# First one-hots ahead of the table's last copies, and one unit's low part on GpSimd with held-back maxima

## The diff under test

The pairs 0 and 1 are put ahead of `table_hi(2, 1)` on ScalarE. VectorE no longer forms unit 13's low part; GpSimd does, half by half, behind its penalties of the windows 38 and 47, and each half waits for a dot (25 and 41). VectorE holds back the maxima of the windows 25 to 29 and 41 to 45 and does them in one go behind the dots of 30 and 46.

```diff
+HELD = 5
+POOL_TURN = {38: 25, 47: 41}
@@ gpsimd, window loop, after the penalty of window w
+                if w in POOL_TURN:
+                    j = sorted(POOL_TURN).index(w)
+                    pool.wait_ge(hi_ready[1], 12 + j + 1)
+                    pool.wait_ge(dot_done, HEAD + POOL_TURN[w] + 1)
+                    nc.gpsimd.tensor_tensor(half(wlo, 1, j), half(raw, 1, j), half(whi, 1, j).bitcast(F32),
+                                            ALU.subtract).then_inc(lo_ready[1], 1)
@@ scalar: the loop's body becomes window_columns(i)
             hi(0, 6)
-            table_hi(2, 1)
+            for i in range(2):
+                window_columns(i)
+            table_hi(2, 1)
+            for i in range(2, WN // 2):
+                window_columns(i)
@@ vector, window loop
+            held = [w + k for w in POOL_TURN.values() for k in range(HELD)]
+            at, due = {}, 0
             for w in range(WN):
+                if w in POOL_TURN.values():
+                    while due < w:
+                        window_peak(due, at[due])
+                        due += 1
                 dot(HEAD + w, 2 + 2 * (w % 3))
-                if w == 24:
-                    lo(1, 6)
-                if w:
-                    window_peak(w - 1, at)
+                if w not in held:
+                    while due < w:
+                        window_peak(due, at[due])
+                        due += 1
                 if w % REGS == 0:
                     columns = block_columns(w // REGS)
-                at = columns[w % REGS]
-            window_peak(WN - 1, at)
+                at[w] = columns[w % REGS]
+            window_peak(WN - 1, at[WN - 1])
```

More of the change, by code:

```diff
@@ L703, in _, with window_columns @@
             hi(0, 6)
-            table_hi(2, 1)
-            act.wait_ge(consts, 23)
-            for i in range(WN // 2):
+            def window_columns(i):
                 act.wait_ge(bcast_done, i + 1)
@@ L723, in _ @@
                                      ACT.Relu, bias=1.0, scale=-1.0).then_inc(hot_kept, 1)
+            act.wait_ge(consts, 23)
+            for i in range(2):
[3 more added lines that the diff above has]
+                window_columns(i)
                 if i == 4:
```

## What the kernel has to compute

```python
feat = jnp.concatenate([n_f[edge_src], n_f[edge_dst]], axis=1)
e_f = relu(feat @ W + b)              # W_hh for edges 0..127, W_oo for the next 640, W_ho for the rest of 8192
logit = (e_f @ W_a + b_a)[:, 0]
m = segment_max(logit, edge_dst)      # maximum over the edges that end in a node
alpha = softmax of logit over the edges with the same edge_dst
z_f = segment_sum(alpha[:, None] * n_f[edge_src], edge_dst)
x = x + relu([n_f, z_f] @ W_n + b_n)  # W_hn for nodes 0..63, W_on for the others; then the second network
```

## Baseline

| | us |
|---|---|
| median of three runs | 744.98 (744.09 to 745.87) |
| the profiled execution, whole | 744.87 |
| its span in the profile | 743.1 |
| PE busy in the span | 703.3 (95%) |
| DVE busy | 506.3 (68%) |
| ACT busy | 383.8 (52%) |
| POOL busy | 221.6 (30%) |

### One profiled run, no edit

One profiled execution on the slowest core, in us unless ns is written; L12 is line 12 of the kernel. 1 busy time (PEld: TensorE's weight loads), 2 busy tenths in 40 slices (PEclk: granted clock), 3 DMA queues, 4 the chain that ended last, 5 costly groups with the idle time before them and its releaser, 6 DMA issues.

```text
span 743.1 us, 9608 instructions
## 1 busy us (share of the span) xinstructions
PE 703.3 (95%) x3313; PEld 553.4 (74%) x3313; DVE 506.3 (68%) x699; ACT 383.8 (52%) x502; POOL 221.6 (30%) x332
## 2 busy tenths in 40 slices
PE   3999998997979999999998999999999999999998
PEld 3877776785646656587777888888888888888886
DVE  5898689397999999848787446544456454465443
ACT  3764989656846553927563424534335434345340
POOL 3282568798898825600500000000000000000000
PEclk9999999999999999999999999999999999999999
DMA  8785322423000003606645564445664546654411
GB/s 313 275 335 191 150 101 71 169 113 114 2 0 1 1 1 141 234 35 249 204 170 203 193 227 162 176 153 186 226 214 132 187 148 221 226 171 168 168 58 58
DMA packets 50060, 114.22 MB, mean 154 GB/s; under 512 B 2246, under 2 KB 35398, under 8 KB 44907
## 3 DMA queue, kind: packets, MB, share of 16 engines
q1 hardware_dynamic: 49418, 112.95, 42.6%
q0 software_dynamic: 160, 0.66, 0.2%
q10 hardware_dynamic: 448, 0.20, 0.1%
HBM read 112.74 MB, written 1.05 MB: 153 GB/s over the span
## 4 chain that ended last, share of the span: by engine, by line
PE 63%; POOL 14%; DVE 7%; ACT 7%; issue 5%; DMA 2%; DVEq 0%; SPq 0%; ACTq 0%
PE ps L1333 18%; PE ps L1335 18%; PE ps L1334 18%; POOL peak L545 5%; POOL oh_src L547 5%; POOL pen L550 5%; PE ps L1303 3%; DVE wlo L826 2%; ACT whi L597 2%; ACT oh_dst L739 2%; ACT chunk_col L655 1%; PE ps L1569 1%; PE ps L1662 1%; PE ps L1324 1%; ACT chunk_gap L650 1%
## 5 line engine op out<-in xcount | busy, mean ns | idle before, releaser
L826 DVE TENSOR_TENSOR wlo<-raw,whi 128x2048 fp32r<-128x2048 f32 x101 | 228.8, 2289 | 64.3 <-ACT whi L597 63.5
L597 ACT ACTIVATE whi<-raw 128x2048 fp32r<-128x2048 f32 x104 | 196.0, 1911 | 88.1 <-PE ps L1335 67.0
L1333 PE MATMUL ps<-whi,nT 128*128 128x512 f32 x392 | 157.6, 402 | 0.2 <-ACT act_g L782 0.2
L1335 PE MATMUL ps<-wlo,nT 128*128 128x512 f32 x392 | 153.6, 392 | 0.0
L1334 PE MATMUL ps<-whi,nT 128*128 128x512 f32 x392 | 153.4, 391 | 0.0
L1018 DVE SCALAR_TENSOR_TENSOR ps<-ps,xt 128x1024 f32<-128x1024 f32 x80 | 97.7, 1221 | 5.5 <-PE ps L1359 4.4
L1333 PE MATMUL ps<-whi,gT_hi 128*128 128x512 f32 x240 | 93.5, 390 | 1.8 <-issue 1.8
L1335 PE MATMUL ps<-wlo,gT_hi 128*128 128x512 f32 x240 | 93.4, 389 | 0.0
L1334 PE MATMUL ps<-whi,gT_lo 128*128 128x512 f32 x240 | 93.4, 389 | 0.0
L1267 DVE TENSOR_TENSOR gw<-act_g,route 128x512 f32<-128x512 f32 x32 | 20.7, 688 | 105.1 <-ACT act_g L790 105.1
L1333 PEld LDWEIGHTS ps<-whi,nT 128*128 128x128 f32 x392 | 74.0, 189 | 18.7 <-issue 3.6
(11 more groups left out here) (269 smaller groups left out, 937.7 us busy)
## 6 DMA issues: line engine op xcount, KB each, us to landing
raw<-n_L_ffn_values_down_dram SPq DMA_DIRECT2D x16, 2048.0 KB, 8.3
raw<-in_L_ffn_values_up_dram SPq DMA_DIRECT2D x16, 2048.0 KB, 7.4
raw<-in_L_gnn_W_hh_dram SPq DMA_DIRECT2D x8, 1024.0 KB, 9.5
raw<-in_L_gnn_W_oo_dram SPq DMA_DIRECT2D x8, 1024.0 KB, 5.6
raw<-in_L_gnn_W_ho_dram SPq DMA_DIRECT2D x8, 1024.0 KB, 4.8
raw<-in_L_gnn_W_hn_dram SPq DMA_DIRECT2D x8, 1024.0 KB, 4.8
raw<-in_L_gnn_W_on_dram SPq DMA_DIRECT2D x8, 1024.0 KB, 5.6
xt<-in_x_dram SPq DMA_DIRECT2D x4, 512.0 KB, 7.3
```

Of the source, the lines that this page charges most:

```text
L597: nc.scalar.activation(half(whi, s, j, down), half(raw, s, j, down), ACT.Copy)\
L826: nc.vector.tensor_tensor(half(wlo, s, j, down), half(raw, s, j, down), half(whi, s, j, down).bitcast(F32), ALU.subtract)\
L1333: nc.tensor.matmul(o, a_hi, b_hi, start=start, stop=False)
L1335: return nc.tensor.matmul(o, a_hi, b_lo, start=False, stop=stop)
```

## Expected

VectorE was taken to set the loop's pace, with the loop's start set by other waits. One-hots -2.9, subtractions -4.4 and flush +3.2 summed to -4.1 us, giving a median of 740.9 us, range 739.1 to 743.3.

## On the chip

Run time went down by 0.59%.

The changed kernel takes **740.9 us** (median of 7 runs, 739.22 to 741.98); the kernel before took 744.9 beside it (7 runs). The medians are 4.0 us apart; the ratio of the two sets of runs is 0.9941, 95% interval 0.9928 to 0.9954, which makes it 4.4 us faster, between 3.4 and 5.4. The forecast was 740.9, in a range of 739.1 to 743.3.

What follows compares the result with a forecast made beforehand.

Steps and rivals of the forecast that it cites:

- The one-hots: Loop start: two pairs fit ScalarE's idle time ahead of the table's copies, bringing dot 1 2.9 us sooner.
- The full clock that I chose over the slow one: First gathers: full speed, dot 1 2.9 us sooner; slow-clock rival 1.7 sooner, 742.1 us, chance 0.22.
- The subtractions: Loop: VectorE loses both of unit 13's subtractions, -4.4 us; GpSimd takes 4.58 us for each half.
- dots at no cost: GpSimd's turns: VectorE's dots go on beneath its subtraction and lose nothing; upper bound 4.58 us each half.
- The rival in which the dots stop: GpSimd's turns: its subtraction stops VectorE's dots, two times 4.58 us; +5.1, 750.0 us, chance 0.06.
- The flush: Held maxima: ten that directly follow another cost 0.32 us more each, +3.2 us.
- Cheap flush: Held maxima: rival in which ten cost 0.8 instead of 3.2 us; gain 6.5, 738.5 us, chance 0.11.
- GpSimd: Loop's end: GpSimd's 18 us of lead shrink to 1.0 us, no loss but no room.
- The lock: Flushed maxima beside GpSimd's small instructions: forecast added nothing; by the skill's rule some 2 us more on ten.
- the 742.9 us: Total if each flushed maximum lost on average half a 0.44 us GpSimd one-hot, some 2 us on ten.
- The sum: Loop's last maximum: -2.9 - 4.4 + 3.2 = -4.1 us, passing through whole to 740.9 us; chance 0.46.

Runs made afterwards that it cites:

- e8: Changed kernel with maxima 24 and 40 behind dots 25 and 41, and PE's first 16 window registers read before the wait for the table's last pieces: 738.75 us, 0.9921.
- e3: Changed kernel with no maximum held back, each following the next dot as before: 744.64 us, ratio 0.9996 to the kernel before.
- e5: Changed kernel with GpSimd's second turn waiting for dot 48 instead of 41, maxima 48 to 52 held: 748.73 us, ratio 1.0049 to the kernel before.
- e1: Kernel before with only the first two pairs of one-hots put ahead of the table's last copies: 741.57 us, ratio 0.9954.
- e4: Kernel before with the maxima held back as in the changed kernel, VectorE still doing the subtractions: 749.30 us, ratio 1.0060.
- e6: Changed kernel with only pair 0's one-hots ahead of the table's last copies: 740.39 us, ratio 0.9940 to the kernel before.
- e7: Changed kernel with maxima 24 and 40 left behind dots 25 and 41 instead of ahead: 739.81 us, ratio 0.9934 to the kernel before.
- e9: The changed kernel run again, unaltered: 740.67 us, ratio 0.9936 to the kernel before.
- e10: e8 with four dots held in each turn instead of five: 738.24 us, ratio 0.9908 to the kernel before.
- e11: e8 run again on another chip: 739.76 us, ratio 0.9924 to the kernel before.
- e2: Changed kernel without the early one-hots; GpSimd's turns and held maxima stay: 744.09 us, ratio 0.9985 to the kernel before.

## Review

### Why the prediction was right, point by point

**The one-hots: forecast 2.9 us, measured 3.28.** They fit where the forecast put them. The full clock that I chose over the slow one came: 1.00, matmuls behind the second 0.23 to 0.24 apart, and from the gather's start to dot 1 2.44 us, forecast 2.43. The 0.4 us too little are the two places where I took a value inside the bounds: the broadcast follows its piece by 0.05 us (172.37 to 172.42), not 0.15; and the gather follows the broadcast's start by 1.60, so the register reads do pass it, where I took 1.89 (175.2 - 173.31). e8 shows the same from the other side.

**The subtractions: forecast 4.4 less, and dots at no cost.** The dots under GpSimd's half take 1.26 us. So does dot 1 at 176.46, with no such half beside it. The rival in which the dots stop is refuted; what a stopped instruction looks like, e3's maxima show. The row that the forecast leaned on here was weaker than it was taken to be: L1129 at 289.36 began 0.10 us ahead of GpSimd's subtraction at 289.46, so it couldn't tell whether one that begins later would be stopped. The choice was right, and the dots that begin beneath GpSimd's halves are what shows it. The halves take 4.61 and 4.62, forecast 4.58.

**The flush: forecast 3.2, measured 3.6.** The size was off by a term that I left out. A dot directly behind a dot lasts 1.26 us and its successor starts 1.18 on, where I counted 1.14 for all: five such dots in each turn, 10 x 0.04 = 0.4. From dot 24 to dot 31 the changed kernel takes 11.21 us (207.44 to 218.65), and as much in the second turn (dot 40 to dot 47, 230.78 to 241.99); seven windows at 1.344 are 9.41, so a turn costs 1.80, of which 1.6 are the five waits. "Cheap flush" is refuted by the 0.52 to 0.55 us from one maximum to the next.

**GpSimd: forecast 1.0 us to spare, measured 1.27.** The second half waited 5.45 us for its dot, forecast 233.3 + 1.3 - 229.5 = 5.1. e5 shows the bound: beyond the spare, each us is paid.

**The lock.** All 74 maxima of the changed kernel (duration ns min/median/max):

```profile
L1105 DVE SCALAR_TENSOR_TENSOR segmax<-pen,logit,segmax x74: 269/276/350, 177.6 to 278.6; 128x64 bf16 x74
```

The longest is 350 ns, though GpSimd was busy 30.88 of 36.50 us near the loop's end. 54 of the 74 begin while GpSimd is inside one of its small instructions, with up to 0.41 us of it still to run, and none waits for its end. The five longest (0.32 to 0.35 us) begin 0.04 to 0.07 us behind the start of a compare or a source one-hot; a maximum that begins more than 0.1 us behind such a start takes 0.27 to 0.29, as one with no GpSimd instruction beside it does. So in this trace the price is at most 0.07 us. Only maxima that begin within the first tenth of a us of a GpSimd instruction pay it, and not all of them: those behind the start of a penalty (L552) pay nothing.

Beside GpSimd's long subtraction, e3's maxima were stopped to its end. The Trainium skill, "SBUF — State Buffer", section "Who interferes with whom", has VectorE and GpSimd share a port pair under an exclusive lock. A VectorE instruction with two SBUF inputs contends there with a GpSimd instruction that reads SBUF; that the first holds the pair for its whole instruction, the section writes in its line on VectorE's two-port modes. For the 128x2048 subtraction e3 agrees with the whole instruction, with 3.58 us. The 1.26 us of the dots agree with the section's statement that a VectorE instruction with at most one SBUF input, outside the two-port modes, doesn't contend with GpSimd. For the 0.44 us one-hots a hold to the end doesn't agree with the 350 ns; the 742.9 us that followed from it didn't come. Whether it is their length or that they read one tensor where the subtraction reads two, no run here separates. One tensor doesn't keep a one-hot out of the contention, though: in the kernel before, one took 4.68 us beside VectorE's subtractions, which had begun 0.03 us ahead of it.

**The sum.** -3.28 - 4.4 + 3.6 = -4.1 in place of -2.9 - 4.4 + 3.2 = -4.1: two misses of 0.4 us cancelled. The mechanism was right; that the total came out at the measured median to a tenth was luck, since the terms were not that good.

### What to carry to other kernels

Before a subtraction is moved to another engine, see which of the paced engine's instructions it can stop: here the dots ran on beneath it and the maxima didn't, and only the reordering turned a move that lost 2.3 us of the loop (e3) into one that gains 0.7. Count what the reordering itself costs: instructions that were hidden behind others show their dependence once they follow each other. And what stands ahead of a loop's first iteration may be cheap on its own engine and still set the start: one pair of one-hots was most of the gain.

### What the runs showed of the hardware

A 128x1024 dot directly behind another lasts 1.26 to 1.27 us instead of 1.22 to 1.23, with the next start 1.18 to 1.19 instead of 1.14 later, with GpSimd's subtraction beside it or without.

PE's register reads run on beside matmuls that are queued ahead: the first gather follows the broadcast's start by 1.60 us where the reads begin there, and by 0.21 where they were put ahead.

The scatter between executions has two places ahead of the loop. The table's last pieces end at one of four times, and these go with the granted clock of two busy stretches:

| Profiled executions | Clock, 70 to 85 us | Clock, 140 to 158 us | Last pieces end |
|---|---|---|---|
| changed kernel, e1, e4, e6, e7, e9, e10, e11 | 1.00 | 1.00 | 173.86 to 174.12 |
| before, e3 | 0.89 | 1.00 | 174.75 |
| e5 | 1.00 | 0.91 | 175.54 |
| e2, e8 | 0.89 | 0.91 | 176.19 and 176.33 |

The first dip goes with 0.75 us, the second with 1.5, both with 2.3. PE was busy in the stretch of the second dip in e8 as in the changed kernel (8.00 of 8.00 us from 150 to 158 in both, at 0.79 and 1.00). Kernels with the same code up to there stand in different rows, e8 and e11 for instance, so it isn't the change. What brings a dip on in some executions and not in others stays open.
